# Two transformer layers on one core: the order of statistics, roots and norms between the two attentions

**Profile.** How to read it: one execution, slowest core, us unless ns; L and a number is a source line. 1 busy time by engine, 2 the same in 40 slices (tenths; PEclk the granted TensorE clock), 3 DMA queues, 4 the chain that set the end, 5 groups by cost and what they waited for, 6 DMA issues and landing times.

```text
span 679.0 us, 16339 instructions
## 1 busy us (share of the span) xinstructions
PE 641.9 (95%) x4716; PEld 421.1 (62%) x4717; DVE 468.7 (69%) x1756; ACT 417.6 (62%) x1140; POOL 194.2 (29%) x317
## 2 busy tenths in 40 slices
PE   5999999999699999999999799999889999999996
PEld 3666777767475656565656366667656565656563
DVE  5563554456648887777777688888867676767675
ACT  3433433366437676767676676666666777776763
POOL 1054000066110037700000046666667790000000
PEclk9999999999789999999999899999999999999999
DMA  9981111016620001100000011111112200000001
GB/s 295 284 263 52 37 43 46 28 36 194 272 63 2 1 22 54 53 9 0 0 0 0 19 36 51 46 50 50 34 37 54 55 0 0 0 0 0 1 18 46
DMA packets 47873, 38.23 MB, mean 56 GB/s; under 512 B 4883, under 2 KB 41555, under 8 KB 47702
## 3 DMA queue, kind: packets, MB, share of 16 engines
q1 hardware_dynamic: 44326, 31.20, 15.3%
q0 software_dynamic: 3072, 6.30, 3.1%
q10 hardware_dynamic: 432, 0.20, 0.1%
HBM read 25.35 MB, written 12.33 MB: 55 GB/s over the span
## 4 chain that ended last, share of the span: by engine, by line
PE 59%; DVE 13%; issue 8%; POOL 6%; SPq 5%; ACT 4%; DMA 3%; DVEq 1%; POOLq 0%; ACTq 0%
PE bank L400 11%; PE bank L415 11%; PE bank L452 10%; PE bank L352 7%; PE bank L477 5%; PE bank L373 5%; DVE sm L1051 4%; ACT sm L1003 3%; PE bank L733 3%; PE bank L720 3%; POOL sorted L1416 2%; PE bank L718 2%; SPq L1346 2%; POOL xn L1419 2%; DVE hst L1029 2%
## 5 line engine op out<-in xcount | busy, mean ns | idle before, releaser
L563 ACT ACTIVATE pr<-sm,nmax 128x128 f32<-128x128 f32 (+3 forms) x272 | 149.9, 552 | 26.3 <-DVE nmax L624 24.6
L624 DVE CUSTOM_DVE_ANT_0 sm<-bank,maskw 128x128 f32<-128x128 f32 (+3 forms) x272 | 121.3, 488 | 16.1 <-issue 12.3
L644 DVE SCALAR_TENSOR_TENSOR resid<-bank,rinv,resid 128x128 f32<-128x128 f32 x264 | 74.1, 343 | 54.7 <-PE bank L477 47.8
L569 ACT ACTIVATE prT<-bank 128x512 f32<-128x512 f32 x100 | 58.3, 583 | 82.3 <-PE bank L415 82.2
L415 PE MATMUL bank<-ident,pr 128*128 128x128 f32 x680 | 97.0, 280 | 3.0 <-DVE resid L644 1.3
L415 PEld LDWEIGHTS bank<-ident,pr 128*128 128x128 f32 x680 | 74.4, 142 | 37.0 <-issue 18.9
L400 PE MATMUL bank<-kT,qT 64*64 64x128 f32 (+3 forms) x1024 | 91.3, 448 | 0.0
L452 PE MATMUL bank<-prT,vv 128*64 128x128 f32 (+3 forms) x512 | 76.0, 439 | 0.0
L733 PE MATMUL bank<-wreg,hT 128*128 x496 | 69.5, 283 | 3.4 <-DVE moe_rows L1061 2.8
L452 PEld LDWEIGHTS bank<-prT,vv 128*64 128x64 f32 x512 | 31.7, 136 | 55.0 <-issue 55.0
L733 PEld LDWEIGHTS bank<-wreg,hT 128*128 128x128 f32 x496 | 60.1, 191 | 8.4 <-issue 5.3
(11 more groups left out here) (200 smaller groups left out, 1076.3 us busy)
## 6 DMA issues: line engine op xcount, KB each, us to landing
moe_rows<-sorted SPq DMA_DIRECT2D x62, 64.0 KB, 1.8
made<-moe_rows SPq DMA_DIRECT2D x62, 64.0 KB, 1.6
sorted<-zeros SPq DMA_DIRECT2D x1, 2560.0 KB, 16.3
wreg<-in_L_ffn_W_dram SPq DMA_DIRECT2D x1, 2048.0 KB, 11.4
wreg<-in_L_ffn_b_dram SPq DMA_DIRECT2D x1, 2048.0 KB, 15.8
wreg<-in_L_ffn_w_gate_dram SPq DMA_DIRECT2D x1, 1792.0 KB, 8.8
wreg<-in_L_ffn_w_up_dram SPq DMA_DIRECT2D x1, 1792.0 KB, 13.0
wreg<-in_L_ffn_w_down_dram SPq DMA_DIRECT2D x7, 256.0 KB, 7.6
```

The costliest lines, as they stand in the source:

```text
L563: nc.scalar.activation(pr[:, par, h, q_off(qt):q_off(qt) + n], sm[:, qt % 2, h, 0:n], ACT.Exp, bias=nmax[:, par, c:c + 1], scale=-1.0, acc ...
L569: copy_turned(A, g, lambda d, s: nc.scalar.activation(d, s, ACT.Copy)).then_inc(A.tc[g], 1)
L624: nc.vector.tensor_tensor_reduce(sm[:, qt % 2, h, 0:n], scores_at(qt, h), maskw[:, T - n:T], A.scale, 3e38, ALU.add, ALU.min, nmax[:, par, ...
L644: ins = nc.vector.scalar_tensor_tensor(t, out_bank(A, h)[:, bass.ts(qt, P)], rinv[:, 2 * qt + h:2 * qt + h + 1], t, ALU.mult, ALU.add)
```

**Old kernel.**

| | us |
|---|---|
| median of 3 runs | 680.95 |
| lowest, highest | 678.89, 683.15 |
| the profiled execution | 680.75 |
| its span in the trace | 679.0 |
| TensorE busy | 641.9 (95%) |
| VectorE busy | 468.7 (69%) |
| ScalarE busy | 417.6 (62%) |
| GpSimd busy | 194.2 (29%) |

**Reference program.**

```python
xn = _layernorm(x)
x = x + _L0_attn_ref(xn, ...)     # causal, 1 head of 128
      + _L0_ffn_ref(xn, ...)      # 7 routed experts, top 1 of 8, and a shared one
xn = _layernorm(x)                # what the change is about
x = x + _L1_attn_ref(xn, ...)     # causal, 16 heads of 64, then y @ w_o
      + _L1_ffn_ref(xn, ...)      # 8 experts, top 2, norms inside
```

**Change tried.**

`dve_normalise` waits, for every batch of layer 1, for that batch's mix, where it waited in batch 0 for all four. The statistics of batch 1 move to the end of the first attention's unit 2, those of batch 2 into its unit 3 (behind the norm of batch 0). Those of batch 3 stay where they were, and the norm of batch 1 now follows them, ahead of the second attention's first copy of v and its masks; the norms of batches 2 and 3 follow masks 0 and 1. ScalarE takes the roots of batches 1 to 3 ahead of its copies of q and k.

```diff
         def dve_normalise(dve, l, b):
-            if l == 1 and b == 0:
-                dve.wait_ge(s_mix0, B)
+            if l == 1:
+                dve.wait_ge(s_mix0, b + 1)
...
             act_turned(act, 1, 0)
+            act_std(act, 1, 1, B - 1)
             act_qk(act, A1, 0, 0)
-            act_std(act, 1, 1, B - 1)
             nc.scalar.activation(warm[:, :], eps[:, :], ACT.Exp)
...
                 dve_normalise(dve, 1, 0)
                 low_parts(PAIRS - 2)
                 low_parts(PAIRS - 1)
+                layer1_stats(2)
...
                 if b == 1:
                     layer1_stats(0)
                     V.memset(fold_rows[0:1, :], 0.0)
+                if b == 2:
+                    layer1_stats(1)
...
-            layer1_stats(1)
-            layer1_stats(2)
             layer1_stats(3)
-            dve_lead(dve, A1, {0: lambda: dve_normalise(dve, 1, 1),
-                               1: lambda: (dve_normalise(dve, 1, 2), fold_half(0)),
-                               2: lambda: dve_normalise(dve, 1, 3)})
+            dve_normalise(dve, 1, 1)
+            dve_lead(dve, A1, {0: lambda: dve_normalise(dve, 1, 2),
+                               1: lambda: (dve_normalise(dve, 1, 3), fold_half(0))})
             fold_half(1)
```

**Predicted.** The prediction took the handover between the attentions, not TensorE's work, to bound the stage. Gains of 2.2 + 1.5 + 3 less 0.5, about 6.2 us, gave 674.7 us, range 671 to 679.5.

**After the run.** Faster: a run takes 1.2% less time than it did.

The whole change takes 672.53 us (median of 5 runs, 672.06 to 676.91) beside 681.65 us before (678.89 to 683.15): ratio 0.9883, 95% interval 0.9865 to 0.9901. In a later series of the same two kernels it took 675.2 us (6 runs, 672.05 to 676.64) beside 680.75 us: ratio 0.9916, interval 0.9885 to 0.9947. So it is faster in both, by 9.1 and by 5.5 us of medians, about 1%; all eleven runs together have a median of 673.75 us.

A forecast was written before the change was run, and what follows sets the result against it.

The forecast's parts named there:

- the 1% that the chances were split at: Whole kernel: chances of faster by over 1% 0.43, within 1% 0.53, slower by over 1% 0.04.
- norm 0 would start when VectorE is through its copies and one batch of statistics: Second attention's first norm: starts at about 168.4, after 0.87 + 0.38 us on VectorE, not after batch 3's mix at 171.8.
- 2.2 + 1.5 us: Handover: transposes start near 171.0, not 173.19, gaining 2.2 us; fold and projection give about 1.5 more if TensorE keeps its clock.
- longer statistics, a longer pause, the clock falls: First attention's last unit: the statistics lengthen TensorE's pause and its clock falls already there; part of the way to about 682 us.
- Its second gain: Behind the projection: two of three statistics batches leave VectorE's path, norm 1 precedes the scores; last fold ends 3 us earlier.
- ScalarE's root ahead of q and k costs some tenths: Second attention's start: ScalarE's root before q and k costs some tenths; 0.5 us is taken off the sum.
- What is gained should stay: After the last fold, near 195.0: TensorE is busy without a break, so the gain of about 6.2 us should stay.
- The strongest way to a loss: Last unit: statistics lengthen TensorE's pause, its clock falls, roots waiting for batch 3 delay q and k; about 682 us.

**Why the prediction came out right in sum, and where its steps were off.**

The forecast was 674.7 us, within 671 to 679.5, a gain of 6.2 us. Measured were 672.53 us against 681.65 (9.1 us less) and, in a second series, 675.2 against 680.75 (5.5 us less). The main cause is two delays in the handover between the two attentions that the change takes away, each shown by itself. (The handover is the stretch from VectorE's add of batch 2 in the first attention, which the change doesn't touch, to the start of the second projection of q and k in the second attention.) VectorE's order of the statistics and norms (with the roots) is the larger: everything but the wait, alone, took 675.2 us, 6.2 us less than before, and shortened the handover by 4.93 us. The wait of norm 0 for the mix of all four batches is the smaller: lifting it alone took 678.26 us, 3.2 us less, with a handover 3.31 us shorter. Together the handover went from 31.26 to 25.13 us in one trace and to 23.69 us in another. What the wait adds to the order is shown by the traces alone (26.33 us without it): the times of the whole change, 672.53 and 675.2 us in two series, don't part it from 675.2 us without its wait. By the first series the gain is 1.2%, by the second 0.8%, on either side of the 1% that the chances were split at.

- The forecast said that norm 0 would start when VectorE is through its copies and one batch of statistics, and that transposes, fold and projection would gain 2.2 + 1.5 us if the clock held. In the trace where it held, the projection of q and k started 3.98 us sooner, counted from the last untouched operation (10.02 us against 14.00). Size and mechanism were right: the transposes came 2.36 us sooner, and fold and projection gave 1.62 us more. What was not said is what bounds it: with the wait alone lifted, the fold was done early and the projection waited 1.89 us for the low part of batch 0 (the transposed rows less their rounded copy). That stands behind the add of batch 3, which waits for GpSimd's mix of batch 3. The mix that norm 0 no longer waits for still holds the projection.
- It allowed for no collision, and one trace had one. Norm 0 ran while GpSimd scaled and mixed batch 3, and its four operations took 2.93 us instead of 1.11. The last norm takes 2.07 or 2.08 us beside GpSimd's low part in every kernel with the new order, and the fold group behind it still waits 0.9 us. The Trainium skill, page "SBUF — State Buffer", "Who interferes with whom", says that VectorE in its two-port modes and GpSimd share one pair of ports as an exclusive lock: the second to start is fully blocked until the first is done. The traces agree: 1.11 us alone, 2.93 us beside two GpSimd operations of 1.14 and 1.27 us.
- It hung the clock on the length of the pause: longer statistics, a longer pause, the clock falls. The moved statistics do leave a pause of 2.12 us in the last unit. In one run of the change the clock fell to half behind it and in another it did not, with the same pause; nor did it fall in the two other kernels that have this pause (without the wait, and with the roots put back). The first handover was 25.13 us, the second 23.69. The Trainium skill, page "TensorE: Matmul & The Clock Gate", Part 1, says that the gate goes by how busy the engine has been recently, and that how many matmuls run at half clock at a kernel's start varies from run to run. The two traces fit that: one kernel, one pause, two clocks.
- Its second gain, 3 us behind the projection from taking statistics off VectorE's path, was somewhat under-sized: it measured 7.57 - 3.98 = 3.59 us, 2.75 us of it in front of the transposes of batch 1, which now start 2.99 us behind the projection instead of 5.74.
- The step that failed is "ScalarE's root ahead of q and k costs some tenths", for which the sum lost 0.5 us. Put back behind q and k, the roots made the handover 1.01 us longer (24.70 against 23.69 us), because norm 1 now stands ahead of v and the masks and waits for them. The copy of q is held back by the roots, by 0.39 us, but the handover doesn't hang on it. So nothing should have been taken off the sum; the times of the two kernels, 675.58 and 675.2 us, don't show the difference.
- Not foreseen at all: behind the router's matmuls the clock is at half in some traces and not in others. From the second projection to the first output projection it is 16.71 us before, 16.67 in the first trace of the change and 15.06 in the second. One kernel shows both, so these 1.65 us can't simply be put down to the change. But the clock fell in all three traces with VectorE's old order and in two of five with the new one; whether the new order makes it likelier to hold is open, and part of the 6.2 us of the order may be this. They may be part of why the change's runs lie between 672 and 677 us, and they are a reason not to subtract the spans of single traces.
- "What is gained should stay" held nearly: from the first output projection to the end of the span it is 467.3 us before, 468.0 and 468.8 us in the two traces of the change.
- The strongest way to a loss (the pause in the last unit, the clock falling there, the roots holding q and k back) happened in its first half, in the trace of the slowest run, together with GpSimd's earlier start. That trace has 1.4 us more of handover; the gain was not lost.

What stays open: what the half clock of the kernel before costs the handover by itself. Six idle matmuls in the pause kept it high, and the piece from the transposes to the projection took 2.59 us instead of 4.56. But they overran the pause by 1.6 us, and the kernel took 681.58 us against 681.44.

**What to carry to other kernels.**

When a wait is lifted, look for the next operation that hangs on the same producer: here an add of another batch kept the projection behind the very mix, and that set the gain, 3.31 us, not the freed 4.64 us of idle VectorE. On a handover where one engine serves several chains, sort its queue by who is waiting; moving two of three batches of statistics off the path and the next norm ahead was worth more here than the wait, 4.93 against 3.31 us of handover. Compare traces from an operation ahead of the change, and take two traces of a kernel before explaining the length of a single operation.

**What the runs showed of the hardware.**

- The same instruction stream with the same 2.12 us pause of TensorE had the clock at half (1.2 GHz) behind it in one run and at full (2.4 GHz) in another. Pauses of 2.86 us (kernel before with the earlier pause filled) and 2.85 us (the wait alone lifted), both with full clock ahead, were followed by half clock.
- The clock also fell where TensorE was busy without a break: in the trace before, 0.68 granted from 200 to 205 us with 5.00 of 5.00 us busy, behind 32 matmuls of 8 columns. In the second trace of the whole change the same work kept 1.00, so the narrow matmuls alone don't decide it. Busy time by stretch, the kernel before:

```profile
195.00:200.00 5.00, 5.00 (x38) 4.71 (x38) 0.74 (x1) 1.76 (x4) 0.00 (x0) 0.98 0.37 82
200.00:205.00 5.00, 5.00 (x39) 4.45 (x40) 2.27 (x11) 1.15 (x4) 0.00 (x0) 0.68 0.34 133
```

And the second trace of the whole change, over the same work:

```profile
190.00:195.00 5.00, 5.00 (x46) 4.92 (x45) 0.03 (x1) 1.01 (x2) 0.00 (x0) 1.00 0.57 159
195.00:200.00 5.00, 5.00 (x54) 2.70 (x52) 4.11 (x18) 3.82 (x13) 0.00 (x0) 1.00 0.13 54
```

- An fp32 matmul of 512 columns is two records of 0.44 us at full clock: six of them took 5.32 us.
